# Graph network on one core: part of the row gathers moves from GpSimd's indirect transfers to row-by-row transfers of ScalarE and SyncE

**Profiler page.** One profiled execution on the slowest core, in us unless ns is written; L12 is line 12 of the kernel. 1 busy time (PEld: TensorE's weight loads), 2 busy tenths in 40 slices (PEclk: granted clock), 3 DMA queues, 4 the chain that ended last, 5 costly groups with the idle time before them and its releaser, 6 DMA issues. The chain is left out here.

```text
span 12278.8 us, 236908 instructions
## 1 busy us (share of the span) xinstructions
PE 8893.6 (72%) x59600; PEld 8116.2 (66%) x59600; DVE 7754.3 (63%) x17430; ACT 2043.8 (17%) x5895; POOL 8989.4 (73%) x9486
## 2 busy tenths in 40 slices
PE   2666668877787766667777777767777777777777
PEld 2656667777777666666777777755666666666666
DVE  4555456666666555545777777755677666667667
ACT  1000000000000000000000000014444444444442
POOL 2777777777777577777777777757777777777776
PEclk6777889999989888888889889888999999989998
DMA  5666445555555444444555555557888888888887
GB/s 132 138 137 137 88 94 117 116 117 116 117 116 118 89 82 82 82 82 95 116 117 116 117 116 116 118 122 202 235 237 236 235 236 236 235 235 237 234 235 205
DMA packets 1439046, 1838.34 MB, mean 150 GB/s; under 512 B 371751, under 2 KB 1003264, under 8 KB 1431525
## 3 DMA queue, kind: packets, MB, share of 16 engines
q0 software_dynamic: 300000, 634.20, 28.9%
q1 hardware_dynamic: 915809, 888.29, 26.7%
q10 hardware_dynamic: 221967, 300.69, 7.9%
HBM read 1361.75 MB, written 458.67 MB: 148 GB/s over the span
## 5 line engine op out<-in xcount | busy, mean ns | idle before, releaser
L653 POOL DMA_INDIRECT p_g<-htab,p_i x6250 | 5915.0, 946 | 1977.3 <-issue 1881.4
L883 PE MATMUL p_pg<-p_g,p_oh 128*120 x33600 | 4832.0, 308 | 1744.5 <-ACTq L679 1422.4
L883 PEld LDWEIGHTS p_pg<-p_g,p_oh 128*120 128x120 f32 x33600 | 4571.3, 213 | 1972.5 <-issue 1942.2
L1257 POOL DMA_INDIRECT a_g<-xlw,a_i x3125 | 2982.3, 954 | 1039.9 <-issue 868.5
L755 DVE SCALAR_TENSOR_TENSOR p_oh<-key,qbase,p_cols 128x600 f32<-128x600 f32 x3370 | 2800.9, 831 | 13.3 <-issue 13.3
L814 DVE SCALAR_TENSOR_TENSOR p_acc<-p_acc,cont,p_pg 120x129 f32<-120x129 f32 x3360 | 1165.2, 347 | 2584.6 <-PE p_pg L883 2346.5
L670 ACT ACTIVATE p_i<-src_i 128x5 int32<-128x5 int32 x1240 | 258.2, 208 | 7567.4 <-DMA p_g<-htab,p_i 6868.5
L1730 PE MATMUL a_px<-a_g,ident 128*128 x1450 | 734.5, 592 | 846.2 <-SPq L1312 786.7
L1719 PE MATMUL a_pg<-a_v,a_into 128*128 128x132 f32 x7000 | 972.2, 289 | 60.6 <-POOL a_v L1276 24.4
L1719 PEld LDWEIGHTS a_pg<-a_v,a_into 128*128 128x128 f32 x7000 | 906.7, 202 | 70.5 <-issue 28.4
L1730 PEld LDWEIGHTS a_px<-a_g,ident 128*128 128x128 f32 x1450 | 240.5, 208 | 927.5 <-issue 926.4
(11 more groups left out here) (231 smaller groups left out, 6830.0 us busy)
## 6 DMA issues: line engine op xcount, KB each, us to landing
a_xj<-xjw ACTq DMA_DIRECT2D x725, 330.0 KB
xjw<-a_g SPq DMA_DIRECT2D x625, 330.0 KB
partial<-p_acc SPq DMA_DIRECT2D x3360, 60.5 KB
a_dst<-in_dst_dram SPq DMA_DIRECT2D x625, 320.0 KB
p_s<-partial SPq DMA_DIRECT2D x2100, 60.5 KB
p_g<-htab,p_i POOLq DMA_INDIRECT x6250
a_g<-xlw,a_i POOLq DMA_INDIRECT x3125
a_xr<-xrw ACTq DMA_DIRECT2D x728, 66.0 KB
```

The source lines that it names most:

```text
L653: pool.indirect_dma_start(gath[:, (k * G + q) * W:(k * G + q + 1) * W], None, table, bass.IndirectOffsetOnAxis(ap=stage[k][:, q:q + 1], ax ...
L883: last = t.matmul(pg[bank(c, k)], onehot[b][:, q * KW:(q + 1) * KW], gath[:, ds(to + q * W, W1)], start=(q == 0), stop=(q == G - 1))
L1257: pool.indirect_dma_start(gbuf[k][:, q * W:(q + 1) * W], None, xlw, bass.IndirectOffsetOnAxis(ap=stage[k][:, q:q + 1], axis=0)).then_inc(s ...
```

**Old kernel.**

- time, median of 3: 12281.55 us
- profiled execution: its time, its span: 12280.62 us, 12278.8 us
- TensorE busy: 8893.6 us (72%)
- VectorE busy: 7754.3 us (63%)
- ScalarE busy: 2043.8 us (17%)
- GpSimd busy: 8989.4 us (73%)
- DMA traffic: 1838.34 MB, mean 150 GB/s
- last gather of the first relational pass, first of the second: 4112.15 us, 4184.78 us
- last gather of the second relational pass, first of attention: 8085.85 us, 8172.32 us
- mean DMA share, 4100 to 6000 us and 8400 to 11900 us: 0.45, 0.85 to 0.86

**Task.**

```python
def _rgcn_layer(x, src, dst, edge_type, w_rel, root, bias):
    seg = dst * NUM_REL + edge_type
    sums = segment_sum(x[src], seg, N * NUM_REL)
    cnt = segment_sum(ones, seg, N * NUM_REL)
    mean = (sums / maximum(cnt, 1.0)[:, None]).reshape(N, NUM_REL, -1)
    return einsum('nrd,rdo->no', mean, w_rel) + x @ root + bias

h = maximum(layernorm(x), 0)
h = relu(_rgcn_layer(h, ..., w_rel1, root1, b1))
x = x + _rgcn_layer(h, ..., w_rel2, root2, b2)
h = maximum(layernorm(x), 0)
# attention: per edge e = leaky_relu(h@W_l [src] + h@W_r [dst]); score = e . att
# softmax of the scores over the edges of a destination, weighted sum of h@W_l [src]
x = x + attention(h, ...) + bias
```

**Change tried.** The last tile of every 16th group, 38 groups in all, is not gathered by GpSimd. ScalarE (relational passes) or SyncE (attention) reads the 128 source numbers of that tile into one partition, loads them into registers 16 at a time, issues 128 transfers of one row each into a separate buffer, 8 at each group over 16 groups, and later one transfer from that buffer into the slot. The separate buffers lie in the table `base` in the first relational pass, so `base` is loaded at the start of the second, and in two buffers of a weight preparation in the second, so ScalarE waits there for that preparation before it fills the index tables. A relational pass has 1670 steps in 167 rounds, not 1680 in 168, and 6 late rounds without steps, not 5. `gate` no longer increments a semaphore of its own behind its waits, so a wait can stand on the next operation. The loops of the rounds are rolled differently.

```diff
-QSTEPS = -(-(GROUPS + NW - 1) // UN) * UN
+QSTEPS = -(-(GROUPS + -(-N // WN) - 1) // UN) * UN
...
-LATE = 5
+LATE = 6
...
+TURN = 16
+TAKE = P // TURN
+BYROW = [TURN * n + TURN + 8 for n in range((GROUPS - TURN - 9) // TURN + 1)]
...
+def gathered(g, slots):
+    return 16 * sum(G - 1 if h in BYROW else G for h in range(g % slots, g + 1, slots))
...
-    def gate(eng, name, *waits):
-        if name not in passed:
-            passed[name] = sem(f"gate_{name}")
+    def gate(eng, *waits):
         for s, v in waits:
             eng.wait_ge(s, v)
-        eng.sem_inc(passed[name])
...
+    class RowByRow:
+        def numbers(self, n):
+            at = (BYROW[n] * G + G - 1) * P
+            self.eng.dma_start(self.which[n % 2], src.rearrange("(a e) -> a e", a=1)[:, at:at + P]).then_inc(self.s_which[n % 2], 16)
+        def take(self, g):
+            n, part = g // TURN, g % TURN
+            if n >= len(BYROW):
+                return
+            if part == 0:
+                self.eng.wait_ge(self.s_which[n % 2], 16 * (n // 2 + 1))
+            if part % 2 == 0:
+                self.values = load(self.eng, self.kind, self.which[n % 2], TAKE * part, 2 * TAKE, N - 1)
+            for m in range(TAKE):
+                p = TAKE * part + m
+                self.eng.dma_start(self.rows[n % 2][p:p + 1, :], self.table[ds(self.values[p % (2 * TAKE)], 1), 0:self.rows[0].shape[1]]).then_inc(self.s_rows[n % 4], 16)
+            if part == 1 and n + 1 < len(BYROW):
+                self.numbers(n + 1)
+        def put(self, g, to):
+            n = BYROW.index(g)
+            self.eng.wait_ge(self.s_rows[n % 4], 16 * P * (n // 4 + 1))
+            self.eng.dma_start(to, self.rows[n % 2]).then_inc(self.s_put, 16)
+        def whole(self, g):
+            if g in BYROW:
+                self.eng.wait_ge(self.s_put, 16 * (BYROW.index(g) + 1))
...
# relational pass, GpSimd
-                            gate(pool, "pool", (s_free, g + 1))
-                            for q in range(G):
+                            gate(pool, (s_free, g + 1))
+                            for q in range(G - 1 if g in BYROW else G):
# relational pass, ScalarE
+                        fetch.numbers(0)
+                        then.act_first(act)
...
-                                gate(act, "act", (s_g[k], 16 * G * (i + 1)))
+                                act.wait_ge(s_g[k], gathered(QSLOTS * i + k, QSLOTS))
+                                fetch.whole(QSLOTS * i + k)
...
+                                g = QSLOTS * i + k
+                                if g + FREED in BYROW:
+                                    slot = (k + FREED) % QSLOTS
+                                    fetch.put(g + FREED, gath[:, (slot * G + G - 1) * W:(slot * G + G - 1) * W + D])
+                                fetch.take(g)
...
# second relational pass
+            def act_first(self, act):
+                act.wait_ge(self.s_wm, 1)
...
# attention, SyncE
-                                gate(sp, "sp", (s_g[k], 16 * G * (i + 1)))
+                                sp.wait_ge(s_g[k], gathered(g, SLOTS))
+                                fetch.whole(g)
...
+                                if g + SLOTS - 1 in BYROW:
+                                    fetch.put(g + SLOTS - 1, gbuf[before][:, (G - 1) * W:])
+                                fetch.take(g)
```

More of the change, by code:

```diff
@@ L98 @@
 assert GROUPS < QPACK and PTOP < 2 ** 24
-assert UN * READ_AT >= GROUPS - 1 + ALOOK and UN == ALOOK and QROUNDS == READ_AT + QT - 1 and QT == NB * BT
-assert (QROUNDS - READ_AT - 6) % 2 == 0 and GROUPS % QSLOTS == FREED and QSLOTS == 2 * FREED
+assert UN * READ_AT >= GROUPS - 1 + ALOOK and UN == ALOOK and QROUNDS == READ_AT + QT - 2 and QT == NB * BT
+assert GROUPS % QSLOTS == FREED and QSLOTS == 2 * FREED
 assert NT == OUTS * OB and 3 * OB * D <= SLOTS * GW
@@ L162, in build, with __init__ @@
                                    mybir.EngineType.Pool, mybir.EngineType.SP)
+    class RowByRow:
+        def __init__(self, name, eng, kind, table, rows, which):
+            self.eng, self.kind, self.table, self.rows, self.which = eng, kind, table, rows, which
+            self.s_which = [sem(f"{name}_which_in{k}") for k in range(2)]
+            self.s_rows = [sem(f"{name}_rows_in{k}") for k in range(4)]
+            self.values, self.s_put = None, sem(f"{name}_rows_put")
+        def numbers(self, n):
[21 more added lines that the diff above has]
+                self.eng.wait_ge(self.s_put, 16 * (BYROW.index(g) + 1))
     class Chain:
@@ L232, in part @@
                 if step == 0:
-                    gate(dve, "dve", (self.s_ea[h], 32 * n + 32))
+                    gate(dve, (self.s_ea[h], 32 * n + 32))
                 if not isinstance(before, int) or before > 0:
-                    gate(dve, "dve", (self.s_op, before))
+                    gate(dve, (self.s_op, before))
                 if step == 0:
@@ L251, in turn @@
             def turn(self, pe, n):
-                gate(pe, "pe", (self.s_op, 10 * n + 10))
+                gate(pe, (self.s_op, 10 * n + 10))
                 if not isinstance(n, int) or n > 0:
-                    gate(pe, "pe", (self.s_key, n))
+                    gate(pe, (self.s_key, n))
                 nc.tensor.transpose(self.pk[:, 0:CH], self.rel[:, :], ident[0:CH, 0:CH]).then_inc(self.s_turned, 1)
             def key(self, dve, n, c):
-                gate(dve, "dve", (self.s_turned, n + 1))
+                gate(dve, (self.s_turned, n + 1))
                 nc.vector.scalar_tensor_tensor(key_f[:, ds(c * CH, CH)], dst_f[:, ds(c * CH, CH)], float(NREL), self.pk[:, 0:CH],
@@ L355, in _ @@
                             sp.wait_ge(s_out[k], 16 * ((NB + 1 - k) // 2))
-                        sp.wait_ge(s_step, 256)
+                        sp.wait_ge(s_step, 240)
                     @block.gpsimd
@@ L591, in all_rounds @@
         def all_rounds(eng, first, body):
[L593 to L605, removed]
+            for i in range(46):
+                body(i // 2, i % 2, first, True)
+            for i in range(46, QROUNDS):
+                body(0, i, False, False)
         def rgcn_pass(name, first, following):
@@ L664, in _ @@
                         a = nc.scalar
+                        fetch = RowByRow(f"{name}_f", act, ACT_, table, then.apart, [tabs[32:33, k * P:(k + 1) * P] for k in range(2)])
+                        fetch.numbers(0)
+                        then.act_first(act)
                         for k in range(QSLOTS):
@@ L668, in release @@
                         def release(m, k, upto):
-                            gate(act, "act", (s_pe, count_q(upto)))
+                            gate(act, (s_pe, count_q(upto)))
                             a.activation(stage[k][:, :], src_i[:, ds(G * m + G * QSLOTS, G)], ACT.Copy).then_inc(s_free, 1)
@@ L699, in read @@
                             if k == 0 and later:
-                                gate(sp, "sp", (s_t, 3 * n - 3))
+                                gate(sp, (s_t, 3 * n - 3))
                             if k == 0 and first:
@@ L722, in body @@
                                 if chunk and k == 6 and not (isinstance(j, int) and j + 3 >= CT):
-                                    gate(sp, "sp", (rels.s_used, 2 * j + c + 1))
+                                    gate(sp, (rels.s_used, 2 * j + c + 1))
                                     rels.fetch(sp, j + 3, c)
                                 then.sync(sp, j, c, k)
[L726 to L743, removed]
+                        all_rounds(sp, first, body)
                         for c in range(QROUNDS, QROUNDS + LATE):
@@ L764, in mean @@
                             if here and k == 2:
-                                gate(dve, "dve", (s_sr[odd], 16 * parts * half + 16 * parts))
+                                gate(dve, (s_sr[odd], 16 * parts * half + 16 * parts))
                                 v.tensor_scalar(inv[:, :], S3[:, :, D], 1.0, None, ALU.max).then_inc(s_c, 1)
@@ L812, in body @@
                                     if not peel:
-                                        gate(dve, "dve", (s_st[k], 16 * i))
+                                        gate(dve, (s_st[k], 16 * i))
                                     v.scalar_tensor_tensor(acc[k][:, :], acc[(k - 1) % ALOOK][:, :], cont[0:KW, ds(s, 1)], pg[bank(c, k)],
@@ L851, in mean @@
                                 if not isinstance(n, int) or n >= 1:
-                                    gate(pe, "pe", (s_cpy, 3 * n), (s_add, n))
+                                    gate(pe, (s_cpy, 3 * n), (s_add, n))
                                 turn(odd, range(0, 4), pT[0])
@@ L899, in __init__ @@
                 self.s_add = s_add
+                self.apart = [base[:, k * D:(k + 1) * D] for k in range(2)]
                 self.wt = sbuf(st, "y2_w", [P, D])
@@ L911, in __init__ @@
                 self.s_out = [sem(f"y2_stored{k}", True) for k in range(2)]
+            def act_first(self, act):
```

(45 more changed lines are left out.)

8 lines of the change are left out of this document (6 added, 2 removed).

**Predicted.** GpSimd's stream of indirect gathers was taken to bound all three passes. From 12281.5 us, less 95 (relational passes), 20 (attention) and 10 (seams), plus 7 (staging wait), came about 12163 us, range 12115 to 12245.

**Outcome.** About level: a run takes 0.29% more time than it did.

The changed kernel took 12319.6 us (median of 12 runs, 12308.68 to 12334.86) against 12283.57 us for the kernel before, ratio 1.0029 with a 95% interval of 1.002 to 1.0038: it is slower by 36 us. That lies outside the predicted range of 12115 to 12245 us, and the direction was not the predicted one. The profiled execution of the changed kernel took 12299.36 us, 20 us under its median and under all of the 12; against the 12280.62 us of the trace before, the traces show 19 of the 36 us.

A forecast was written before the change was run, and what follows sets the result against it.

The forecast's parts named there:

- Relational passes gain 95 us, since ScalarE idles for about 6 us of each 6.25.: Relational passes: 38 gathers of 1.25 us fewer a pass, ScalarE's idle time hiding the row transfers; 95 us gained.
- In attention the added 4.1 us just fills 4.0 us of idle time; 20 of 47.5 us are kept.: Attention: SyncE's waits take up the row transfers, but slots are released later; 20 of 47.5 us gained.
- The half microsecond for loading numbers: Row transfers: loading numbers estimated at 0.5 us, part of about 4.1 us extra issue time a group.
- It ends slower if SyncE needs 7.0 us a group, by queueing small transfers on busy DMA.: Attention: 7.0 us a group instead of 6.25 loses 456 us, some 12640 us in all; chance of slower 0.08.
- Seams: 10 us saved, 7 lost.: Between passes: 5 us a pass saved by fewer steps; 7 us lost in pass 2 as staging waits.
- The 9 us that the extra late round was to give back: Seams: an extra late round returns some 9 of the 14 us saved by ten fewer steps.
- The 7 us lost by waiting for the weight preparation: Pass 2: staging waits for the head product ending at 4191.4, against a first gather at 4184.78; 7 us lost.
- The waits on the operations gain nothing on GpSimd.: GpSimd: moving waits off separate slots gains nothing, its gap being 0.30 us with or without a gate.

The follow-up runs named there:

- the long hold: Changed kernel without row transfers in attention, SyncE raising and waiting on its own semaphore 72 times at even, 56 at odd groups: 12378.82 us, ratio 1.0085 to the kernel before.

**Why the prediction was wrong.**

**The main cause.** In attention SyncE announces each group of five gathered tiles, fetches its tables and hands its slot back to GpSimd. The row transfers took the last idle time of SyncE there, and SyncE became the engine that sets the pace. Per group SyncE did 1.9 us of its own work without them (window of 3819 us less 2675 us of waits, over some 606 groups) and 6.05 us with them (3979 us less 318 us). GpSimd needs 6.25 us for five gathers. To those 6.05 us come 0.52 us a group of waits that SyncE couldn't use for its work: 219.3 us in all for destination numbers, which land some 4.6 to 7.5 us after their issue and are waited for at the next group, and 84.7 us for TensorE. That makes 6.57 us (4101.0 us over 624 groups), of which only 8.2 us in all are waits for a gather. Slots are released later, GpSimd waits 234.8 us for releases where it had waited 61.2, and attention's gathers take 4101 us, not 3936. With the row transfers taken out of attention alone the kernel took 12138.6 us, not 12319.6.

That SyncE's time is enough to cause the loss was shown by a kernel without any row transfer in attention whose SyncE was kept busy with 64 pairs of a semaphore's raise and a passed wait at each group: 12378.8 us and 4170.6 us of gathers. With 34 pairs (2.2 us) the time stayed at 12141 us, and with half the row transfers, which took the same 2.2 us, it was 12118.3 us. So the cost begins somewhere between 2.2 and 4.15 us added to a group; where, and how steeply, was not measured. The 64 pairs held SyncE longer than the row transfers do (about 4.45 us a group against 4.15), so the run doesn't show that the transfers themselves add nothing. The DMA engines were not fuller: their share of busy time from 8400 to 11900 us was 0.85 before, 0.83 after, and 0.83 with the long hold. But the landings of destination numbers on the chain of waits from 9000 to 9300 us were 5.7 us long on average with the row transfers and 5.0 before, so a part of the wait for them may be the transfers' own. That part was not separated.

The Trainium skill, Trainium Kernel Development and Optimization, Key Constraints, says that queues of SyncE, ScalarE and GpSimd run on the same 16 DMA engines and that issuing from several only saves the sequencer's issue time. The traces agree: what was moved was 1.25 us of GpSimd's issue for 128 rows, and what SyncE paid for the same 128 rows was 128 x 0.40 = 51 us plus the loads, spread over 16 groups.

**Step by step.**

- *Relational passes gain 95 us, since ScalarE idles for about 6 us of each 6.25.* Right: with and without the row transfers there, attention having none, the kernel took 12138.6 and 12232.7 us, 94.1 us apart. Each of the 76 gathers taken away was worth 1.24 us. ScalarE had room for its bursts of eight, 2.9 to 3.8 us long, and their loads; GpSimd waited 1.8 us in all for its tables.
- *In attention the added 4.1 us just fills 4.0 us of idle time; 20 of 47.5 us are kept.* This is the step that failed. The two sizes were good: 4.15 us were added, and 4.3 us of waits a group were there. The half microsecond for loading numbers had no row behind it and held (1.0 to 1.2 us at every second group). But the balance was read as break-even with a small gain, where it is a loss. The 4.15 us would have had to use up nearly all of the waits, and they could not: from the changed kernel without row transfers in attention to the one with them, the waits for gathers went from 2151.1 to 8.2 us, but those for a landing only from 445.5 to 219.3 us, since they end when the data is there and not when SyncE has time, and those for TensorE, which SyncE waits for before it frees a slot, went from 74.5 to 84.7 us. The term measured +165 us in the traces, +174 us in the times, in place of -20.
- *It ends slower if SyncE needs 7.0 us a group, by queueing small transfers on busy DMA.* The side was right, the size too large (it was 6.57 us), and the reason in the main wrong: it was SyncE's own issue time, and busy DMA was not needed for it.
- *Seams: 10 us saved, 7 lost.* The saving was far too small: with no row transfers anywhere the changed kernel was 43.6 us under the one before, and its two seams (the gaps of GpSimd between the passes) were 41.7 us shorter. The prediction took the ten steps dropped at the end of a relational pass for 14 us. In the trace before, from the last gather of the first pass (4112.15) to its last step (4150.26) it is 38 us; after the change it is 14 us (4061.04 to 4075.07); at the second pass it went from 41 to 15 us. Why ten steps cost that much was not tried; in the timeline they alternate with the reading and turning of sums. The 9 us that the extra late round was to give back did not show: from the last step to the end of the head product it is 41.1 us before and 41.6 after at the first seam, and from the last step to attention's first gather 45.2 and 43.5 us at the second. The 7 us lost by waiting for the weight preparation were right: ScalarE's filling of the tables now begins at that product's end, and from the last step to the first gather it is 42.1 us where it had been 34.5. How much of the 43.6 us is the round and how much comes from waits that now stand on the operations themselves was not separated; the second does show in VectorE's chain of small operations at the second seam, where 0.15 us gaps between them are gone.
- *The waits on the operations gain nothing on GpSimd.* Nothing speaks against it: the gap before a gather stayed 0.30 us.

Together, each against the kernel before measured beside it: 43.6 us gained with no row transfers anywhere, 94.1 us more by those of the relational passes, and 36.0 us lost in the whole change, which leaves 173.8 us lost by those of attention. The change is two gains of 138 us and one loss of 174. The loss is what the other three leave, so that the sum comes out is no check of it; the 165 us in the traces are. The forecast total missed by 157 us although its term for attention was off by 194: the seams gave 41 us more than it had for them, and that was luck.

**How much the landing adds.** With the wait for the destination numbers put off by one group the kernel took 12186.5 us, 133 us less than the changed kernel (126 against the kernels before), with all row transfers kept. So that wait is some 70% of the loss once SyncE has no slack. Yet this kernel is 48 us slower than with no row transfers in attention, though it has 38 gathers less. SyncE's waits were down to 161 us, of which 111.9 us were for TensorE (51 waits, the longest 15.0 us), so its own time is by then 6.08 of its 6.35 us a group. Whether the rest is these waits or uneven groups (a load of 16 numbers at every second, five more every fifth, the copy into the slot at every sixteenth) was argued from the trace and not tried.

The Trainium skill, Perfetto Trace Analysis, DMA Instruction — HWDGE, says that the profile's window of a DMA instruction ends when the sequencer is done with it, and that the movement of the data lies outside. This trace agrees: the instruction for the destination numbers at 10004.61 us lasts 0.41 us, and SyncE waited for it until 5.85 us after its start.

**What to carry to other kernels.**

Before work is moved to an engine that "mostly waits", split its waits by what they wait for. Here time spent waiting for the bottleneck engine could be filled (2151.1 us of it down to 8.2), time spent waiting for a landing only by half (445.5 to 219.3), and time spent waiting for a third engine not at all (74.5 to 84.7); an engine that hands buffers back needs some of the first kind left over. Up to some amount a filled engine costs nothing, so the amount to move is found by halving it: here half the transfers in attention gave 12118 us, none 12139 and all 12320. At the end of a pass, price a removed step by the distance between the steps in the timeline there, not by its instructions; and when a wait is added at a seam, look at what begins right when it ends, even if the seam as a whole got shorter.

**What the runs showed that was not expected.**

- A transfer of one 528-byte row with its address from a register took SyncE 228 ns in its instruction and 0.40 us in a row of eight; a load of 16 numbers into registers took 1.0 to 1.2 us. One GpSimd gather of 128 such rows repeats every 1.25 us, so a tile fetched row by row cost about 40 times as much of the issuing engine's time (51 us).
- A raise of a semaphore and a wait on it that is already met took 65 ns together on SyncE.
- A hold with no transfers made attention slower than the row transfers did (4170.6 against 4101.0 us of gathers) at an estimated equal length. Its length in the long run was not measured by itself; from its waits (312 us, of which 108 us are its own) it comes to about 4.5 us a group, not 4.15, and with it SyncE's own 6.34 us a group are already more than the 6.25 us of five gathers.
